# Index tables by long rows and transposes, and a reordered preparation, in a graph network kernel

**Profile.** How to read it: one execution, slowest core, us unless ns; L and a number is a source line. 1 busy time by engine, 2 the same in 40 slices (tenths; PEclk the granted TensorE clock), 3 DMA queues, 4 the chain that set the end, 5 groups by cost and what they waited for, 6 DMA issues and landing times. The chain is left out here.

```text
span 2305.2 us, 52402 instructions
## 1 busy us (share of the span) xinstructions
PE 2071.8 (90%) x14246; PEld 1645.6 (71%) x14246; DVE 2027.2 (88%) x9892; ACT 1682.1 (73%) x3960; POOL 1379.5 (60%) x1415
## 2 busy tenths in 40 slices
PE   5899999999999999988988998999998989779993
PEld 4688888887878787766766576666676767677773
DVE  6799998989999999998888698877899988999994
ACT  2688888888788888866656775556766765788885
POOL 3577777740777777266774276771365653177646
PEclk8999999999999999999999999999999998999997
DMA  7787777765666666456987566886555544666542
GB/s 118 137 230 220 208 221 211 225 201 156 179 186 191 183 191 175 122 162 177 254 235 216 160 180 198 242 241 196 157 172 157 167 144 140 154 209 197 181 150 93
DMA packets 563729, 422.72 MB, mean 183 GB/s; under 512 B 82500, under 2 KB 490608, under 8 KB 563439
## 3 DMA queue, kind: packets, MB, share of 16 engines
q1 hardware_dynamic: 519103, 330.32, 49.7%
q0 software_dynamic: 43904, 88.44, 14.7%
q10 hardware_dynamic: 432, 0.60, 0.1%
HBM read 225.97 MB, written 194.74 MB: 183 GB/s over the span
## 5 line engine op out<-in xcount | busy, mean ns | idle before, releaser
L1012 POOL DMA_INDIRECT er<-u,slot_rows x588 | 566.6, 964 | 435.5 <-issue 308.7
L484 ACT ACTIVATE ob<-zb,fbias,ri 128x128 f32<-128x128 f32 x784 | 320.9, 483 | 4.3 <-DVE ri L559 2.9
L1121 POOL DMA_INDIRECT out_rows<-hT,logit_c x196 | 197.3, 1007 | 159.2 <-issue 158.5
L1025 POOL DMA_INDIRECT found_rows<-table_d,chunk_i x196 | 185.2, 945 | 154.0 <-DVE chunk_i L1653 59.0
L1012 POOL DMA_INDIRECT er<-in_x,src_all x196 | 189.1, 965 | 103.5 <-issue 46.2
L764 DVE SCALAR_TENSOR_TENSOR g1T<-bseg,g1T,bank 128x128 f32<-128x128 uint8 x567 | 196.3, 346 | 46.0 <-PE bank L1369 22.1
L578 DVE TENSOR_SCALAR x<-yb,mv,ri 128x128 f32<-128x128 f32 x784 | 236.7, 370 | 0.0
L1012 POOL DMA_INDIRECT er<-in_x,dst_all x196 | 195.1, 995 | 63.6 <-issue 46.1
L450 ACT ACTIVATE xT<-bank 128x512 f32<-128x512 f32 x196 | 116.3, 593 | 152.4 <-PE bank L382 151.3
L398 PEld LDWEIGHTS bank<-ws_s,h2T 128*128 128x128 f32 x1568 | 208.1, 195 | 7.3
L411 PE MATMUL bank<-w2a_s,xT 128*128 128x128 f32 x1568 | 211.2, 279 | 0.3 <-DVE ri L559 0.3
(11 more groups left out here) (252 smaller groups left out, 5593.8 us busy)
## 6 DMA issues: line engine op xcount, KB each, us to landing
xr<-in_x SPq DMA_DIRECT2D x196, 256.0 KB
u<-e SPq DMA_DIRECT2D x196, 256.0 KB, 3.4
out_rows<-ob SPq DMA_DIRECT2D x196, 256.0 KB
hs_d<-er SPq DMA_DIRECT2D x147, 256.0 KB
u<-r SPq DMA_DIRECT2D x98, 256.0 KB
hr<-hs_d SPq DMA_DIRECT2D x98, 256.0 KB
bseg<-seg_d SPq DMA_DIRECT2D x147, 128.0 KB
msg_d<-mrow SPq DMA_DIRECT2D x49, 256.0 KB
```

Source lines behind the costliest of these rows:

```text
L484: op = nc.scalar.activation(ob[:, k, j, :], zb[:, u % 4, j, :], ACT.Identity, scale=ri[:, u % 4, 0, j:j + 1], bias=fbias[:, u % 4, j:j + 1])
L1012: gp.indirect_dma_start(er[:, t % 4, j, 0:D], None, rows, bass.IndirectOffsetOnAxis(ids[:, t * J + j:t * J + j + 1], 0)).then_inc(done[t % ...
L1025: gp.indirect_dma_start(found_rows[:, k, j, :], None, table_d, bass.IndirectOffsetOnAxis(chunk_i[:, PAIR * r + j:PAIR * r + j + 1], 0)).th ...
L1121: gp.indirect_dma_start(out, bass.IndirectOffsetOnAxis(scat_all[:, t * J + j:t * J + j + 1], 0), hT[:, t * T + j * P:t * T + (j + 1) * P], ...
```

**Old kernel.**

| what | us |
|---|---|
| time, median of 3 runs (2300.29 to 2304.13) | 2302.01 |
| the profiled execution, its time | 2307.06 |
| the profiled execution, its span | 2305.2 |
| busy in the span: TensorE (PE) | 2071.8 |
| VectorE (DVE) | 2027.2 |
| ScalarE (ACT) | 1682.1 |
| GpSimd (POOL) | 1379.5 |
| TensorE busy from 70 to 80 us | 2.42 |
| TensorE busy from 80 to 90 us | 10.00 |

**Computes.**

```python
def _L0_gnn_ref(h, w, src, dst, W1, b1, W2):
    m = jnp.concatenate([h[src], w], axis=1)
    tmp = jax.nn.relu(m @ W1.T + b1)
    h_N = jax.ops.segment_sum(tmp, dst, num_segments=N_NODES)
    h_total = jnp.concatenate([h, h_N], axis=1)
    return jax.nn.relu(h_total @ W2.T)

def _transformer_conv(x, src, dst, Wq, bq, Wk, bk, Wv, bv, Ws, bs):
    q, k, v, skip = x @ Wq + bq, x @ Wk + bk, x @ Wv + bv, x @ Ws + bs
    logits = jnp.sum(q[dst] * k[src], axis=-1) * (1.0 / jnp.sqrt(d))
    m = jax.ops.segment_max(logits, dst, num_segments=n)
    e = jnp.exp(logits - m[dst])
    z = jax.ops.segment_sum(e, dst, num_segments=n)
    alpha = e / jnp.maximum(z[dst], 1e-16)
    return jax.ops.segment_sum(alpha[:, None] * v[src], dst, num_segments=n) + skip

x = _layernorm(x + _L0_gnn_ref(x, edge_attr_3, src, dst, W1, b1, W2))
h = x
for l in range(3):                       # L1_gnn
    h = _transformer_conv(h, src, dst, Wq[l], ..., bs[l])
    if l < 2: h = jax.nn.relu(h)
x = _layernorm(x + h)
```

**Modification.** The index tables of sources, targets and slots are loaded as 49 rows of 2 KB, made float32 on VectorE where they are integers, transposed on TensorE (four transposes for each table) and copied from PSUM into their columns. For the targets and the slots the transposes stand in iteration 1 and the copies in iteration 2. The scatter table goes to DRAM and back in SBUF's layout. The nine operations of the bias split move from VectorE to GpSimd, behind the gathers of tiles 0 and 1. On VectorE the attribute split stands ahead of the segment order, and the steps behind them move by one or two iterations. Node tiles 0 to 3 are loaded by explicit early transfers.

```diff
         firsts_d = nc.dram_tensor("firsts_d", (1, NC), I32).ap()
-        scat_d = nc.dram_tensor("scat_d", (NT, P, J), I32).ap()
+        scat_d = nc.dram_tensor("scat_d", (P, NC), I32).ap()
         attr_d = nc.dram_tensor("attr_d", (3 * ATTRS, NS), BF16).ap()
...
 
-            if on(-2):
+            if on(-2) and i + 2 >= 4:
                 t, k = i + 2, (u + 2) % 4
-                if not isinstance(t, int) or t >= 4:
-                    sp.wait_ge(dve_node, step_at(t - 3, Y_STEP))
+                sp.wait_ge(dve_node, step_at(t - 3, Y_STEP))
                 sp.dma_start(xr[:, k], rows_of(x, node_row(t))).then_inc(x_in[k], 16)
+
+        def early_load(sp, t):
+
+            sp.dma_start(xr[:, t], rows_of(x, node_row(t))).then_inc(x_in[t], 16)
 
...
                         pe.wait_ge(dve_node, step_at(i - 1, Z_STEP))
+                    if t == 0:
+                        pe.wait_ge(biases_ready, 1)
                     if z_free is not None:
...
         relu_ready = sem("relu_ready")
-        bi_in = [sem(f"bi_in{k}") for k in range(4)]
+        bi_in = [sem(f"bi_in{k}") for k in range(1)]
         soft_pe, soft_act, soft_dve, lanes_in = (sem(n) for n in ("soft_pe", "soft_act", "soft_dve", "lanes_in"))
...
         s_wt = sem("s_wt")
+        bias_step_done, biases_ready = sem("bias_step_done"), sem("biases_ready")
+        raw_ready, raw_T, src_ready, dst_ready, slots_ready = (
+            sem(n) for n in ("raw_ready", "raw_T", "src_ready", "dst_ready", "slots_ready"))
         s_lb, pool_biased = sem("s_lb"), sem("pool_biased")
...
 
+        src_raw, src_rows_f = (x1[0:NT, n].rearrange("t j f -> t (j f)") for n in (2, 3))
+        dst_raw, dst_rows_f = (e1T[0:NT, n] for n in range(2))
+        slot_raw = r1[0:NT, 0].rearrange("t j f -> t (j f)")
         w1b_rows = x1[0:TERMS, 1, 0, :]
...
         def _(sp):
+            sp.dma_start(src_raw.bitcast(I32), xsrc_idx.rearrange("t p j -> t (p j)")).then_inc(s_src, 16)
+            early_load(sp, 0)
             for a, b in ((wqT_s, wqT), (wkT_s, wkT)):
...
             sp.dma_start(bscol_s[:, :], bs_col).then_inc(s_wn, 16)
-            sp.dma_start(src_all[:, :].rearrange("p (t j) -> p t j", j=J), xsrc_idx.rearrange("t p j -> p t j")).then_inc(s_src, 16)
+            early_load(sp, 1)
+            sp.dma_start(attr_raw, wT.rearrange("a (q n) -> (a q) n", q=P // ATTRS)).then_inc(attr_io, 16)
             for a, shift in ((dp, 0), (di, 1), (dn, 2)):
...
                 if i == SRC_FIRST:
+                    early_load(sp, 2)
                     sp.dma_start(bvcol_s[:, :], bv.rearrange("l d -> d l"), allow_slow_non_contiguous=True).then_inc(s_seg, 16)
-                    sp.dma_start(attr_raw, wT.rearrange("a (q n) -> (a q) n", q=P // ATTRS)).then_inc(attr_io, 16)
                     sp.dma_start(which[:, :], which_part).then_inc(attr_io, 16)
...
                 if i == SRC_FIRST + 1:
-                    sp.dma_start(slot_all[:, :].rearrange("p (t j) -> p t j", j=J),
-                                 slot_ids.rearrange("t p j -> p t j")).then_inc(s_slots, 16)
-                    sp.dma_start(dst_all[:, :].rearrange("p (t j) -> p t j", j=J), xdst_idx.rearrange("t p j -> p t j")
-                                 ).then_inc(s_dst, 16)
+                    early_load(sp, 3)
                     sp.wait_ge(consts_ready, 1)
...
                     sp.dma_start(chunk_i[:, :], firsts_d.broadcast_to([P, NC])).then_inc(s_firsts, 16)
-                if i == SRC_FIRST + 4:
+                if i == SRC_FIRST + 5:
+                    sp.dma_start(dst_raw.bitcast(I32), xdst_idx.rearrange("t p j -> t (p j)")).then_inc(s_dst, 16)
+                    sp.dma_start(slot_raw, slot_ids.rearrange("t p j -> t (p j)")).then_inc(s_slots, 16)
                     sp.wait_ge(ord_ready, 1)
...
                     sp.wait_ge(scat_ready, 1)
-                    sp.dma_start(scat_d.rearrange("t p j -> p t j"),
-                                 idx_all[:, :].rearrange("p (t j) -> p t j", j=J)).then_inc(s_scout, 16)
+                    sp.dma_start(scat_d, idx_all[:, :]).then_inc(s_scout, 16)
                 if i == 9 and on(0):
...
                     sp.wait_ge(soft_dve, 6 * NG * LAYERS)
-                    sp.dma_start(scat_all[:, :].rearrange("p (t j) -> p t j", j=J), scat_d.rearrange("t p j -> p t j")
-                                 ).then_inc(bi_in[0], 16)
+                    sp.dma_start(scat_all[:, :], scat_d).then_inc(bi_in[0], 16)
                 if on(1):
...
             gp.wait_ge(s_id, 5)
-            gp.wait_ge(s_src, 16)
+            gp.wait_ge(src_ready, 1)
 
...
 
+            def then(op, n):
+
+                op.then_inc(bias_step_done, 1)
+                gp.wait_ge(bias_step_done, n)
+
             for t in range(4):
...
                     rows_in(t, j, x, src_all, g_in)
+                if t == 1:
+                    gp.wait_ge(s_wt, 2)
+                    gp.wait_ge(s_b, 32)
+                    for k in range(2):
+                        gp.wait_ge(g_in[k], 64)
+                    then(gp.tensor_copy(bias_raw[:, MID_AT:], bias_raw[:, SKIP_AT + D:SKIP_AT + 2 * D]), 1)
+                    then(gp.tensor_copy(bias_raw[:, LAST_AT:MID_AT], bias_raw[:, LAST_AT - D:LAST_AT]), 2)
+                    then(gp.tensor_tensor(bias_raw[:, SKIP_AT:LAST_AT], bias_raw[:, SKIP_AT:LAST_AT],
+                                          bias_rest[:, 0:LAYERS * D], ALU.add), 3)
+                    then(gp.tensor_copy(biases[:, :], bias_raw), 4)
+                    then(gp.tensor_tensor(bias_rest, bias_raw, biases[:, :], ALU.subtract), 5)
+                    then(gp.tensor_copy(biases[32:64, :], bias_rest[32:64, :]), 6)
+                    then(gp.tensor_copy(biases[64:96, :], bias_rest[64:96, :]), 7)
+                    then(gp.tensor_tensor(bias_raw[64:96, :], bias_rest[64:96, :], biases[64:96, :], ALU.subtract), 8)
+                    then(gp.tensor_copy(biases[64:96, :], bias_raw[64:96, :]), 9)
+                    gp.sem_inc(biases_ready, 1)
             for i in range(1, NT):
...
             rank_row(NT - 2, 1)
-            gp.wait_ge(s_dst, 16)
+            gp.wait_ge(dst_ready, 1)
             for t in range(4):
...
         def _(pe):
+            def columns(rows, ps):
+
+                for j in range(J):
+                    mm = nc.tensor.transpose(ps[:, j * NT:(j + 1) * NT], rows.rearrange("t (p j) -> t j p", j=J)[:, j],
+                                             ident[0:NT, 0:NT])
+                mm.then_inc(raw_T, 1)
+
             pe.wait_ge(s_id, 5)
+            pe.wait_ge(raw_ready, 1)
+            columns(src_rows_f, bank[6])
             pe.wait_ge(s_w, 48)
...
             def src_step(i, u, on, node):
-                if i == SRC_FIRST + 3:
+                if i == SRC_FIRST + 4:
                     pe.wait_ge(ord_ready, 1)
+                    pe.wait_ge(src_ready, 1)
                     for k in range(2):
...
                     pe.wait_ge(attr_io, 144)
+                if i == 1:
+                    pe.wait_ge(scat_ready, 1)
+                    pe.wait_ge(raw_ready, 2)
+                    columns(dst_rows_f, bank[6])
+                    pe.wait_ge(s_slots, 16)
+                    columns(slot_raw, bank[7])
+                if i == 3:
+                    pe.wait_ge(dst_ready, 1)
+                    pe.wait_ge(slots_ready, 1)
                 if on(0):
...
             def src_step(i, u, on, node):
-                if i == -2:
+                if i == -4:
                     act.wait_ge(parts_ready, 1)
...
 
+            def table_of(ps):
+
+                return ps[:, 0:NC].rearrange("p (j t) -> p t j", j=J)
+
+            dve.wait_ge(s_src, 16)
+            nc.vector.tensor_copy(src_rows_f, src_raw.bitcast(I32)).then_inc(raw_ready, 1)
             nc.vector.memset(eps_s[:, :], EPS)
...
                 nc.vector.memset(parts[k:k + 1, :], 1.0)
+            dve.wait_ge(raw_T, 1)
+            nc.vector.tensor_copy(src_all[:, :].rearrange("p (t j) -> p t j", j=J), table_of(bank[6])).then_inc(src_ready, 1)
             dve.wait_ge(s_w, 48)
...
             op.then_inc(s_wt, 1)
-
-            dve.wait_ge(s_b, 32)
-            nc.vector.tensor_copy(bias_raw[:, MID_AT:], bias_raw[:, SKIP_AT + D:SKIP_AT + 2 * D])
-            link(nc.vector.tensor_copy(bias_raw[:, LAST_AT:MID_AT], bias_raw[:, LAST_AT - D:LAST_AT]))
-            link(nc.vector.tensor_tensor(bias_raw[:, SKIP_AT:LAST_AT], bias_raw[:, SKIP_AT:LAST_AT],
-                                         bias_rest[:, 0:LAYERS * D], ALU.add))
-            link(nc.vector.tensor_copy(biases[:, :], bias_raw))
-            link(nc.vector.tensor_tensor(bias_rest, bias_raw, biases[:, :], ALU.subtract))
-            nc.vector.tensor_copy(biases[32:64, :], bias_rest[32:64, :])
-            link(nc.vector.tensor_copy(biases[64:96, :], bias_rest[64:96, :]))
-            link(nc.vector.tensor_tensor(bias_raw[64:96, :], bias_rest[64:96, :], biases[64:96, :], ALU.subtract))
```

(30 more changed lines are left out.)

**Predicted.** Opening bound by transfers and prologue order, not arithmetic; from about 85 us the first edge phase keeps TensorE full. Gains 12 + 9 + 3 - 1, about 23 us, gave 2279 us, range 2267 to 2292 us.

**Effect.** The kernel needs nearly the same time, 0.39% less.

The kernel with the change took 2294.3 us (median of 8 runs, 2289.1 to 2297.01), the kernel before beside it 2301.15 us. The ratio is 0.9961 with a 95% interval of 0.9948 to 0.9974: faster by about 9 us by the ratio (0.0039 of 2301.15 us; the medians lie 6.9 us apart), less than half of the 23 us forecast.

The account below looks back on a forecast made before the run.

Parts of the forecast that it names:

- 12 us for the preparation: Prologue before the first product with biases: 2 KB index rows and the bias split on GpSimd gain 12 of possible 18 us.
- the pace-setters: Prologue: biases at about 37 us, third and fourth gathered tiles at about 44 and 49 us, set the pace.
- The second term: Scatter table store, 16.8 us in small pieces, holding attribute loads: rows of 784 bytes remove about 9 of TensorE's 10.01 us.
- The third term: Last stage, scatter table fetched back: of the 4.59 us a segment row waits behind it, 3 us gained.
- The cost of 1 us for the transposes: Iterations 1 and 2 of the prologue: the transposes and VectorE copies cost about 1 us.
- The way to the other side: GpSimd's slow narrow casts hold biases and third gathered tile beyond 75 us; gains eaten, about 2310 us; chance slower 0.03.
- the forecast's terms: Bias split on GpSimd from about 18 us: 2.6 us for each of six operations, 2 us for three short ones.

**Why the prediction was wrong.**

**Main cause of the outcome.** The gain comes from the scatter table's new layout; what the rest of the change won and lost nearly cancels. Stored in 16-byte pieces, the table took 16.8 us to land and held SyncE's next issues for 10.76 us, so that TensorE stood for 10.01 us waiting for attributes. With only this table's layout changed in the kernel before, the kernel took 2288.64 us against 2299.61 us, a ratio of 0.9948 (0.9933 to 0.9964); the whole change brought no more (0.9961, 0.9948 to 0.9974).

**The step that failed: 12 us for the preparation.** The forecast had the first product with biases move from 55 us to about 43 us, because index tables in long rows free the queues and the bias split leaves VectorE. It moved to 54.17 us, 1.06 us, no more than the spread between two executions of the old preparation (1.54 us). The parts of the step:

- That the first gather starts near 5.5 us was nearly right (6.65 us), and worth little: gathered rows are not what the prologue waits for. The forecast made GpSimd's third and fourth gathered tiles the pace-setters; the biases were ready at 33.7 us and not used until 54.2 us, and with the bias split put back on VectorE, and so all gathers issued by 27.0 instead of 43.3 us, the product came only 3.1 us earlier. Of these, 2.9 us were there already at VectorE's first sum of a node tile, which reads no gathered row.
- TensorE's waits for node tiles did vanish, 17.6 us in sum before. From VectorE's first sum of a node tile (the first node sum) to the first product with biases it took 23.9 us (30.26 to 54.17 us) instead of 30.9 us (24.38 to 55.23 us). But the first node sum came 5.9 us later, and 7.0 less 5.9 is the 1.1 us that was left.
- Why it came later: the attribute split, now ahead of the segment order, had to wait for its loads until 16.82 us; then the segment order ran from 20.5 to 30.3 us, 9.8 us instead of 5.6 us, because GpSimd's bias split (23.1 to 33.7 us) ran beside it. TensorE, in whose program the transposes of the segment order stand ahead of the next node tile, waited 15.72 us for it. The forecast priced the move to GpSimd by GpSimd's own duration and not by what it does to VectorE.
- What the runs show in its place: with the bias split back on VectorE the segment order takes 5.6 us and the first product comes at 51.07 us. With only the order of the two VectorE steps put back it is 53.45 us, as GpSimd's work then slows the next step, the split of W1, to 9.3 us. With both put back it is 49.23 us. So the move to GpSimd cost some 3 to 4 us; the long rows with the early node tiles brought 4 to 5 us, against the old preparation with the scatter table's new layout (53.69 us). Positions are from one execution each, and TensorE's granted clock was not the same in all.

The Trainium skill, "GPSIMD Engine Reference", section 8 (Key points), says that GpSimd shares its SBUF interfaces with VectorE and contends with VectorE instructions that run in a two-port mode or have two SBUF inputs. The trace agrees: beside GpSimd's bias split a cast within SBUF went from 0.29 to 2.04 us and the pair of scans, which name two SBUF inputs (the same tile), from 0.89 to 2.12 us, whereas four batch-norm statistics with one SBUF input kept their 0.87 us. In which mode the cast ran the trace does not show.

**The second term, 9 us for the store, was right in its mechanism** and a little small: from the first product with biases to the first load of the target phase the whole change gained 10.6 us (482.6 less 472.0), the scatter table's layout alone 11.0 us. The term left out the clock: behind the gap TensorE's granted clock was at its lower level (0.50 of 2.4 GHz from 75 to 80 us), and the next three groups of products took 3.9 us instead of 2.1 us, which adds 1.8 us to the gap of 10.01 us. The gain reached the target phase undiminished, as the forecast said of a phase that keeps TensorE full.

**The third term, 3 us in the output stage, was too large.** From the issue of the load of the scatter table to the first output row it took 14.3 us before (1989.59 to 2003.93 us) and 12.3 to 13.0 us in the five kernels with the new layout of this table: 1.3 to 2.1 us. With the layout alone changed, the chain that ended last has no wait for a transfer there any more (1965 to 1995 us); why no more than 2.1 of the 4.59 us came of it is not shown. In the total it is lost: from the first output row to the last the six executions took 291.7 to 296.0 us.

**The cost of 1 us for the transposes fits.** From the fifth node sum to the first product with biases it took 5.1 us in the two kernels with the old index tables and 6.0 to 6.4 us in the four with transposes.

**The way to the other side** that was named, slow casts on GpSimd, did not occur (1.03 to 1.12 us each; the whole split took 10.6 us, where the forecast's terms make 17.6 us; from 18 us on these give 35.6 us for the biases, not the 37 us that it named). The harm went through VectorE.

**What to carry to other kernels.**

A transfer in pieces of a few bytes cost most here where it stood in front of transfers that somebody waited for; look in the queue for the issue that takes 10 us, not for the largest table. A gap can cost more than its length: TensorE's granted clock fell in this one, and the products behind it took 1.8 us longer. Work moved to GpSimd must be priced by the VectorE operations that run beside it, since each of them may last as long as GpSimd's own, as 0.29 us became 2.04 us here. And a prologue with several engines in order moves by the last wait only: list every wait before the first useful product, and put ahead what needs the earliest data.

**What the runs showed of the hardware that was not expected.**

VectorE and GpSimd went in step while both worked within SBUF. With the segment order put first and the bias split on GpSimd, a cast of 36x128 elements, 0.18 us otherwise, lasted 1.94 us beside a subtraction of 2.13 us, and ended with it (28.08 and 28.01 us); a copy of 0.22 us lasted 2.11 us beside the next subtraction of 2.12 us. The Trainium skill, "SBUF — State Buffer", section Terms, calls the shared port pair exclusive, held for a full instruction, the loser blocked; these rows agree.

Pieces of 16 bytes did not take equally long both ways. In the trace of the kernel before, the 18,816 pieces of the three table loads in the first 45 us took 9.05 ns each on average on their DMA engine, the 6,272 of the store after 58 us 32.6 ns. Over 16 engines that is 3.5 us for each load (6,272 x 9.05 ns / 16) and 12.8 us for the store. Gathers and other transfers ran on the same engines meanwhile, and there is one store only, so whether the direction is the reason is not shown. That three such loads cost the preparation less (4 to 5 us together with the late node tiles) than the one store cost the stretch behind it (11.0 us) agrees with the longer times of its pieces.
